# Local attention scores of a token tile: masks from two row groups, one exponential over two banks

## The chip, the cores and the metric

The kernel runs on one core of a Trainium2 chip. The metric is the time of one launch in device microseconds, as the median of several runs.

## The reference

Tokens are two sequences (B = 2) of S = 1024 with D = 128 channels. The kernel must compute one layer of two attentions, a mixture of experts beside it, and a gated sum:

```
xn = layernorm(x)
s  = xn + global_attention(rmsnorm(xn))       # 16 heads of 8, 4 key/value heads, causal
s  = s  + local_attention(rmsnorm(s))         # same heads, window WIN = 32
g  = silu(mixture_of_experts(xn))             # 8 experts, hidden 256, best 4, SwiGLU
out = x + s * g

# local attention, for query i and key j:
diff = i - j
mask = (diff >= 0) & (diff < 32)
scores = where(mask, q @ k.T / sqrt(8), -1e30)
probs  = softmax(scores);  o = probs @ v
```

The change touches the local attention alone, in the step from queries and keys to the exponentials.

## The kernel before

The program is a list of steps that `schedule()` writes out once. Every engine walks over this list and issues what it has to do in each step: TensorE the products, ScalarE the exponentials and silus, VectorE the elementwise work, SyncE the DMAs, GpSimd the constants at the start. Engines meet by counting semaphores only. The order on an engine is that of the list.

The list has three stretches. First weights and projections are prepared. Then come 72 steps `("G", u)` of the global attention: scores of 32 rows in four row groups (L676), exponentials of 1024 columns (L916), values products (L689). From about 172 us on come the steps `("F", n, half)` of the experts. Each n is one half of an expert's hidden layer for 512 tokens. TensorE makes the gate product in `half` 0 and the up product in `half` 1, each as three fp16 products of 512 columns (L815), and in `half` 1 the down product of three steps earlier in fp32 (L843, two passes). ScalarE makes the silu (L944), VectorE the rest (L1303, L1312, L1315). Gate and up results share a ring of three banks, so a later product waits for the silu or for VectorE to have read the bank (semaphores `silu_done`, `up_evacuated`). Biases of the down product are put in by L841 (8 rows, fp32), results are copied by L951 and turned back by L855.

The local attention hangs beside these steps. There are 16 token tiles `lt` of 128 tokens, in eight pairs `r`. A pair hangs its steps at `at`, `at + 2`, ... of the halves of the experts' steps: at `at` the scores `S` of its first tile and the exponentials `E` of *both* tiles, at `at + 2` the scores of its second tile, then values (L775, L780), turns and projection (L792 to L802). So ScalarE issues all exponentials of a pair one behind the other, between two silus of the experts, and exponential and silu need different tables (the rows ACT_TABLE_LOAD).

A tile has four blocks of 32 keys. For a block, TensorE writes 256 columns (4 heads of a group by 64 queries) in two products: a mask (L756), which puts a large negative number wherever a key is outside the window of a query, and the scores themselves (L758), added on top. The mask is the product of `far`, 128 x 128, a large number on the diagonal, and `outside`, 128 x 64, repeated over the four heads. Two blocks fill one bank, `LS[0]` or `LS[1]`; these are a `half` of the tile. A half is one exponential of 512 columns (L927), and the next scores in a bank wait for the exponential that read it (`local_exp_done`).

`far` and `outside` are written by GpSimd at the start, `outside` in `band_mask`.

Of the kernel before, what the change touches and what calls it, by code (L numbers as in the profile page):

```python
# [18 lines left out]
B, S, D = 2, 1024, 128  # L19
T = S // 128  # L20
H, KVH, HD = 16, 4, 8
J = H // KVH
WIN = 32
E, I = 8, 256
# [9 lines left out]
EXP_SCALE = 1.0 / (QKSCALE * QKSCALE * HD ** 0.5)  # L34
# [26 lines left out]
QW = 2 * WIN  # L61
# [18 lines left out]
def schedule():  # L80
# [35 lines left out]
    last = NU + 2  # L116
# [54 lines left out]
    u = 4  # L171
    while any(queues):
        side = sum(key[-1] in TENSOR_LOAD for key in between[u])
        queues[0:2] = sorted(queues[0:2], key=lambda q: -TENSOR_LOAD.get(q[0][-1], 0) if q else 0)
        for queue in queues:
            while queue:
                key = queue[0]
                k = key[-1]
# [14 lines left out]
    beside = [[] for _ in range(halves)]  # L193
# [5 lines left out]
    for r in range(NPAIRS):  # L199
        b, i = divmod(r, NPAIRS // B)  # L200
        at = (FIRST_LOCAL, SECOND_LOCAL)[b] + i * PAIR_HALVES
        beside[at] += [("S", 2 * r, half) for half in range(2)] + [("E", 2 * r + i, half) for i in range(2) for half in range(2)]
        beside[at + 2] += [("S", 2 * r + 1, half) for half in range(2)]
        beside[at + 5].append(("L", r, "values"))
        beside[at + 8].append(("L", r, "turn"))
        beside[at + 11].append(("L", r, "turn back"))
        beside[at + 15].append(("L", r, "project"))
# [13 lines left out]
def gated_attention_moe_kernel(nc, hidden, n1, n2, g_wq, g_kvd, g_ku, g_vu, g_wo, l_wq, l_wk, l_wv, l_wo,  # L221
# [3 lines left out]
    ACT = mybir.ActivationFunctionType  # L225
# [4 lines left out]
    with ctx:  # L230
        def sb(name, shape, dt=fp32):
            return ctx.enter_context(nc.sbuf_tensor(name, shape, dt))

        def sem(name):
            return ctx.enter_context(nc.semaphore(name))
# [44 lines left out]
        qT = qkT[:, :, 0:J, :]  # L280
        kT = qkT[:, :, J, :]
        kz = sb("kz", [128, B, BLK, KVH * WIN], fp16)
# [3 lines left out]
        far = sb("far", [128, 128], fp16)  # L286
        outside = sb("outside", [128, QW], fp16)
# [31 lines left out]
        def bank(i, n=1):  # L319
            return ps[:, i * 512:(i + n) * 512]  # L320
# [5 lines left out]
        LS = [bank(0), bank(1)]  # L326
# [5 lines left out]
        def local_p(lt):  # L332

            n = lt % 4
            at = (n % 2) * 4 * J * QW
            return P[:, n // 2, at:at + 4 * J * QW].rearrange("p (a j q) -> p a j q", a=4, j=J)
# [28 lines left out]
        s_band = sem("local_mask_written")  # L365
# [34 lines left out]
        s_ex = sem("exp_done")  # L400
        s_pv = sem("pv_done")
        s_lsc = sem("local_scores_done")
        s_lex = sem("local_exp_done")
# [130 lines left out]
        def _(pe):  # L534
# [201 lines left out]
                if u - 2 >= 0:  # L736
                    pv(u - 2)

            def local_scores(lt, half):

                b, t = divmod(lt, T)
                n = 2 * lt + half
                if n == 0:
                    pe.wait_ge(s_ex, 2 * NU)
                else:
                    pe.wait_ge(s_lex, n - 1)
                if t == 0 and half == 0:
                    pe.wait_ge(s_kz, 16 * KVH * (2 * b + 2))
                    for i in range(T):
                        pe.wait_ge(s_turn[i], 16 * (B + b + 1))  # L750
                if n == 0:
                    pe.wait_ge(s_band, 4)
                s = LS[n % 2]
                band = outside[:, :].rearrange("p (o q) -> p o q", o=1).to_broadcast([128, J, QW])
                for i in range(2):
                    nc.tensor.matmul(s[:, i * J * QW:(i + 1) * J * QW], far[:, :], band, start=True, stop=False)  # L756
                    at = t * 128 + (2 * half + i) * WIN
                    last = nc.tensor.matmul(s[:, i * J * QW:(i + 1) * J * QW], kz[:, b, 4 * t + 2 * half + i, :], qT[:, b, :, at:at + QW],  # L758
                                            start=False, stop=True)
                last.then_inc(s_lsc, 1)  # L760

            def local_pv(r):

                b, t0 = divmod(2 * r, T)
                value_bank_evacuated()
                values_out[0] = r + 1
                pe.wait_ge(s_lex, 4 * r + 4)
                if t0 == 0:
                    pe.wait_ge(s_vb[b], 16 * 16)
                o = [LO[i * LOH:(i + 1) * LOH, :].rearrange("p (j q) -> p j q", q=128) for i in range(2)]  # L770
                for kb in range(4):
                    n = QW if kb < 3 else WIN
                    for i in range(2):
                        lt, t = 2 * r + i, t0 + i
                        last = nc.tensor.matmul(o[i][:, :, kb * WIN:kb * WIN + n], vb[:, b, 4 * t + kb, :], local_p(lt)[:, kb, :, 0:n],  # L775
                                                start=kb == 0, stop=kb == 3 and t == 0, skip_group_check=True)
                for i in range(2):
                    lt, t = 2 * r + i, t0 + i
                    if t > 0:
                        last = nc.tensor.matmul(o[i][:, :, 0:WIN], vb[:, b, 4 * t - 1, :], local_p(lt - 1)[:, 3, :, WIN:QW],  # L780
                                                start=False, stop=True, skip_group_check=True)
                last.then_inc(s_lpv, 1)
# [83 lines left out]
        def _(act):  # L866
# [49 lines left out]
                        nc.scalar.activation(P[:, u % 4, part * 1024:(part + 1) * 1024], PAIR[(2 * u + part) % 3], ACT.Exp,  # L916
                                             scale=EXP_SCALE).then_inc(s_ex, 1)

            def local_job(lt, half):
                b = lt // T  # L920
                if lt == 0 and half == 0:
                    act.wait_ge(s_pv, NU)
                if lt >= 4 and half == 0:
                    act.wait_ge(s_lpv, (lt - 3) // 2 + 1)
                n = 2 * lt + half
                act.wait_ge(s_lsc, n + 1)
                nc.scalar.activation(local_p(lt)[:, 2 * half:2 * half + 2, :, :].rearrange("p a j q -> p (a j q)"), LS[n % 2],  # L927
                                     ACT.Exp, scale=EXP_SCALE).then_inc(s_lex, 1)

            def local_step(r, k):  # L930
                if k == "values":
# [37 lines left out]
        def _(pool):  # L969
            linked = [0]  # L970

            def link(ins):

                ins.then_inc(s_plink, 1)
                linked[0] += 1
                pool.wait_ge(s_plink, linked[0])
# [31 lines left out]
            link(nc.gpsimd.memset(v[:, 1, :, :, :], 0.0))  # L1008
            nc.gpsimd.memset(v[:, 1, :, :, HD:HD + 1], 1.0).then_inc(s_zero, 1)

            def band_mask():

                link(nc.gpsimd.memset(wide[:, :], 0.0))
                link(nc.gpsimd.affine_select(out=wide[:, :], in_=wide[:, :], compare_op=ALU.is_ge, fill=-FAR, base=0,
                                             pattern=[[1, 128 + WIN]], channel_multiplier=-1))
                link(nc.gpsimd.affine_select(out=wide[:, :], in_=wide[:, :], compare_op=ALU.is_ge, fill=-FAR, base=WIN - 1,
                                             pattern=[[-1, 128 + WIN]], channel_multiplier=1))
                for c in range(4):
                    nc.gpsimd.tensor_copy(outside[32 * c:32 * c + 32, :], wide[32 * c:32 * c + 32, 32 * c:32 * c + QW]).then_inc(s_band, 1)
                    pool.wait_ge(s_band, c + 1)  # L1020

            def global_step(u):
                if u == BANDED:
                    band_mask()

            steps = {"G": global_step}
# [354 lines left out]
```

## Time and profile before

| | |
|---|---|
| median of 3 runs | 376.44 us (376.31 to 376.52) |
| time of the profiled execution | 376.39 us |
| its span | 374.5 us |
| TensorE busy | 342.2 us (91%) |
| VectorE busy | 297.8 us (80%) |
| ScalarE busy | 242.4 us (65%) |
| granted TensorE clock | 1.0 of full speed |

The span is what the profile shows from first to last instruction; the time has what lies around it as well. A matmul row's time reaches from its start to its modelled end, and the next may start before that end, so what products cost in a row is read from start to start. The number in brackets at a timeline row is the idle time of the engine ahead of it, with what ended it.

### The profile page before, as it was taken

Reading aid. Unit: us, or ns where it says so; the run is one execution under the profiler, and the core shown is the slowest. Engines: PE = TensorE matmul, PEld = TensorE weight load, DVE = VectorE, ACT = ScalarE, POOL = GpSimd, SP = SyncE. Lnnn points to the kernel's source line nnn. Section 1 sums busy time; section 2 is a strip of 40 time slices with the busy share of each in tenths; the row PEclk is TensorE's granted clock in tenths of the full one; section 3 lists DMA queues with packets and bytes.
Section 4 is the critical chain, followed back from the end, with each engine's and each line's share of the span. In section 5 each row is a group of like instructions: output and inputs, shape, how many; then the busy total and the mean of one; then the engine's idle time right before and its main releaser. Section 6 shows DMA issues by size and latency. Waiting matters only on the chain.

```text
span 374.5 us, 6138 instructions
## 1 busy us (share of the span) xinstructions
PE 342.2 (91%) x2181; PEld 156.7 (42%) x2181; DVE 297.8 (80%) x715; ACT 242.4 (65%) x306; POOL 11.4 (3%) x30
## 2 busy tenths in 40 slices
PE   1888899999999999989999899999999999999995
PEld 1653233223223333224455445555445554545552
DVE  5987986787774785886999997799995986859774
ACT  1589998999989999995272453624437263463631
POOL 8400000000000000000000000000000000000000
PEclk9999999999999999999999999999999999999999
DMA  5940170002011032088202251030133510301000
GB/s 146 312 119 6 41 256 3 0 19 54 0 38 35 2 52 37 4 205 103 15 8 112 38 109 53 3 112 1 42 49 70 178 45 3 112 0 30 1 0 28
DMA packets 54429, 22.82 MB, mean 61 GB/s; under 512 B 40128, under 2 KB 50032, under 8 KB 54144
## 3 DMA queue, kind: packets, MB, share of 16 engines
q1 hardware_dynamic: 54400, 22.44, 25.0%
q8 instruction: 17, 0.28, 0.3%
q14 instruction: 12, 0.10, 0.1%
HBM read 13.16 MB, written 1.11 MB: 38 GB/s over the span
## 4 chain that ended last, share of the span: by engine, by line
PE 65%; ACT 14%; DVE 14%; issue 6%; DMA 1%; DVEq 0%; ACTq 0%
PE ps L815 16%; PE ps L689 12%; PE ps L843 11%; ACT P L916 7%; PE ps L676 5%; PE ps L631 3%; PE ps L775 3%; PE ps L704 2%; DVE P L1303 2%; ACT L944 2%; DVE P L1312 2%; PE ps L663 2%; ACT P L944 1%; PE ps L758 1%; PE ps L756 1%
## 5 line engine op out<-in xcount | busy, mean ns | idle before, releaser
L916 ACT ACTIVATE P<-ps 128x1024 f32<-128x1024 f32 x144 | 134.7, 1043 | 7.6 <-PE ps L676 7.4
L944 ACT ACTIVATE P<-ps,gub 128x512 f32<-128x512 f32 x64 | 43.2, 686 | 60.3 <-PE ps L815 59.2
L689 PE MATMUL ps<-P,v 128*32 128x512 f32 x576 | 76.3, 604 | 0.4 <-DVE oT L1273 0.2
L843 PE MATMUL ps<-P,dnT 128*128 128x512 f32 x128 | 65.5, 595 | 0.0
L1303 DVE TENSOR_SCALAR P<-ps,gub 128x512 f32<-128x512 f32 x64 | 47.7, 746 | 12.1 <-PE ps L815 12.1
L815 PE MATMUL ps<-xh,guh 128*128 128x512 f16 x128 | 48.7, 381 | 6.0 <-ACT P L944 4.4
L1312 DVE SCALAR_TENSOR_TENSOR P<-P,wb 128x512 f32<-128x512 f32 x64 | 43.7, 683 | 6.3 <-ACT P L944 6.1
L815 PE MATMUL ps<-xl,guh 128*128 128x512 f16 x128 | 48.5, 379 | 0.0
L815 PE MATMUL ps<-xh,gul 128*128 128x512 f16 x128 | 48.5, 379 | 0.0
L1315 DVE SCALAR_TENSOR_TENSOR P<-P 128x512 f32<-128x512 f32 x64 | 44.3, 692 | 2.2
L676 PE MATMUL ps<-qkT 32*128 32x512 f16 x288 | 28.5, 383 | 7.2 <-ACT P L916 7.1
L676 PEld LDWEIGHTS ps<-qkT 32*128 32x128 f16 x288 | 8.0, 90 | 57.3 <-ACT P L916 53.8
L843 PEld LDWEIGHTS ps<-P,dnT 128*128 128x128 f32 x128 | 23.9, 190 | 12.2 <-issue 2.0
L815 PEld LDWEIGHTS ps<-xh,guh 128*128 128x128 f16 x128 | 12.5, 98 | 24.9 <-issue 9.4
L927 ACT ACTIVATE P<-ps 128x512 f32<-128x512 f32 x32 | 17.4, 595 | 6.1 <-PE ps L758 6.1
L934 ACT ACTIVATE oT<-ps 128x512 f32<-128x512 f32 x8 | 4.8, 597 | 24.3 <-PE ps L780 24.3
L815 PEld LDWEIGHTS ps<-xh,gul 128*128 128x128 f16 x128 | 12.5, 98 | 15.1
L815 PEld LDWEIGHTS ps<-xl,guh 128*128 128x128 f16 x128 | 12.5, 98 | 14.4 <-issue 9.9
L689 PEld LDWEIGHTS ps<-P,v 128*32 128x32 f32 x576 | 11.5, 108 | 15.6 <-issue 10.5
L1273 DVE COPY oT<-ps 128x512 f32<-128x512 f32 x16 | 11.0, 690 | 6.7 <-PE ps L689 6.7
L756 PE MATMUL ps<-outside,far 128*128 128x256 f16 x64 | 14.8, 273 | 0.0
L758 PE MATMUL ps<-qkT,kz 128*128 128x256 f16 x64 | 14.8, 273 | 0.0
(157 smaller groups left out, 414.8 us busy)
## 6 DMA issues: line engine op xcount, KB each, us to landing
wb<-combine_rows SPq DMA_DIRECT2D x8, 1024.0 KB, 5.9
P<-_L_ffn_gate_up_proj_dram SPq DMA_DIRECT2D x4, 512.0 KB, 6.6
vb<-kz SPq DMA_DIRECT2D x2, 1024.0 KB, 5.6
xs<-in_L_attn_hidden_dram SPq DMA_DIRECT2D x4, 256.0 KB, 3.9
P<-in_L_ffn_down_proj_dram SPq DMA_DIRECT2D x1, 1024.0 KB
qkT<-stk SPq DMA_TRANSPOSE x32, 2.5
kz<-qkT SPq DMA_DIRECT2D x16, 32.0 KB, 2.0
vb<-v SPq DMA_DIRECT2D x32, 9.0 KB, 1.9
```

The costliest lines, as they stand in the source:

```text
L676: last = nc.tensor.matmul(banks[c], kT[32 * c:32 * c + 32, b, kt * 128:(kt + 1) * 128], qT[32 * c:32 * c + 32, b, :, t * 128:(t + 1) * 128 ...
L689: last = nc.tensor.matmul(OB[32 * c:32 * c + 32, :], v[:, b, kt, c, :], P[:, u % 4, c * 512:(c + 1) * 512], start=first, stop=u in ENDS)
L756: nc.tensor.matmul(s[:, i * J * QW:(i + 1) * J * QW], far[:, :], band, start=True, stop=False)
L758: last = nc.tensor.matmul(s[:, i * J * QW:(i + 1) * J * QW], kz[:, b, 4 * t + 2 * half + i, :], qT[:, b, :, at:at + QW], start=False, stop ...
L815: last = nc.tensor.matmul(RING[m % 3], w[:, 4 * e + quarter, :], src[:, b, x0:x0 + CH], start=(w, src) == (guh, xh), stop=w is gul)
L843: nc.tensor.matmul(Y, dnT[:, r, :], up[:, m % 4, :], start=False, stop=r == E * IT - 1).then_inc(s_dn, 1)
L916: nc.scalar.activation(P[:, u % 4, part * 1024:(part + 1) * 1024], PAIR[(2 * u + part) % 3], ACT.Exp, scale=EXP_SCALE).then_inc(s_ex, 1)
L927: nc.scalar.activation(local_p(lt)[:, 2 * half:2 * half + 2, :, :].rearrange("p a j q -> p (a j q)"), LS[n % 2], ACT.Exp, scale=EXP_SCALE) ...
L944: nc.scalar.activation(act_in[:, n % 4, :], RING[(2 * n) % 3], ACT.Silu, scale=ALPHA / ACC, bias=gub[:, e, i:i + 1]).then_inc(s_gs, 1)
L1303: nc.vector.tensor_scalar(up[:, n % 4, :], RING[(2 * n + 1) % 3], gub[:, e, IT + i:IT + i + 1], ACC * (1.0 + LIMIT), ALU.add, ALU.min).the ...
L1312: nc.vector.scalar_tensor_tensor(a, a, SILU_MAX, wb[:, r // IT, :], ALU.min, ALU.mult).then_inc(s_gw_, 1)
L1315: nc.vector.scalar_tensor_tensor(up[:, m % 4, :], up[:, m % 4, :], ACC * (1.0 - LIMIT), a, ALU.max, ALU.mult).then_inc(s_a, 1)
```

## The change

A tile is now one step instead of two halves. TensorE writes both banks: two masks of 512 columns, one from rows 0 to 31 into `LS[0]` and one from rows 32 to 63 into `LS[1]`, and then the four score products of 256 columns as before. It signals once, and ScalarE makes one exponential of 1024 columns over both banks. The scores of a tile wait for the whole exponential of the tile before.

For a mask of 32 rows to reach all 128 keys, `far` must hold the diagonal block of its rows in each of the four column blocks. GpSimd copies it there in `diagonal_blocks`, at the step of global unit 9, once 18 exponentials are done; `band_mask` moves ahead to unit 0. The local scores wait for seven instead of four of these steps.

```diff
--- before.py
+++ after.py
@@ -199,8 +199,8 @@
     for r in range(NPAIRS):
         b, i = divmod(r, NPAIRS // B)
         at = (FIRST_LOCAL, SECOND_LOCAL)[b] + i * PAIR_HALVES
-        beside[at] += [("S", 2 * r, half) for half in range(2)] + [("E", 2 * r + i, half) for i in range(2) for half in range(2)]
-        beside[at + 2] += [("S", 2 * r + 1, half) for half in range(2)]
+        beside[at] += [("S", 2 * r)] + [("E", 2 * r + i) for i in range(2)]
+        beside[at + 2].append(("S", 2 * r + 1))
         beside[at + 5].append(("L", r, "values"))
         beside[at + 8].append(("L", r, "turn"))
         beside[at + 11].append(("L", r, "turn back"))
@@ -736,27 +736,27 @@
                 if u - 2 >= 0:
                     pv(u - 2)
 
-            def local_scores(lt, half):
+            def local_scores(lt):
 
                 b, t = divmod(lt, T)
-                n = 2 * lt + half
-                if n == 0:
+                if lt == 0:
                     pe.wait_ge(s_ex, 2 * NU)
+                    pe.wait_ge(s_band, 7)
                 else:
-                    pe.wait_ge(s_lex, n - 1)
-                if t == 0 and half == 0:
+                    pe.wait_ge(s_lex, lt)
+                if t == 0:
                     pe.wait_ge(s_kz, 16 * KVH * (2 * b + 2))
                     for i in range(T):
                         pe.wait_ge(s_turn[i], 16 * (B + b + 1))
-                if n == 0:
-                    pe.wait_ge(s_band, 4)
-                s = LS[n % 2]
-                band = outside[:, :].rearrange("p (o q) -> p o q", o=1).to_broadcast([128, J, QW])
-                for i in range(2):
-                    nc.tensor.matmul(s[:, i * J * QW:(i + 1) * J * QW], far[:, :], band, start=True, stop=False)
-                    at = t * 128 + (2 * half + i) * WIN
-                    last = nc.tensor.matmul(s[:, i * J * QW:(i + 1) * J * QW], kz[:, b, 4 * t + 2 * half + i, :], qT[:, b, :, at:at + QW],
-                                            start=False, stop=True)
+                for half in range(2):
+                    rows = slice(32 * half, 32 * half + 32)
+                    band = outside[rows, :].rearrange("p (o q) -> p o q", o=1).to_broadcast([32, 2 * J, QW])
+                    nc.tensor.matmul(LS[half], far[rows, :], band, start=True, stop=False, skip_group_check=True)
+                for half in range(2):
+                    for i in range(2):
+                        at = t * 128 + (2 * half + i) * WIN
+                        last = nc.tensor.matmul(LS[half][:, i * J * QW:(i + 1) * J * QW], kz[:, b, 4 * t + 2 * half + i, :], qT[:, b, :, at:at + QW],
+                                                start=False, stop=True, skip_group_check=True)
                 last.then_inc(s_lsc, 1)
 
             def local_pv(r):
@@ -764,7 +764,7 @@
                 b, t0 = divmod(2 * r, T)
                 value_bank_evacuated()
                 values_out[0] = r + 1
-                pe.wait_ge(s_lex, 4 * r + 4)
+                pe.wait_ge(s_lex, 2 * r + 2)
                 if t0 == 0:
                     pe.wait_ge(s_vb[b], 16 * 16)
                 o = [LO[i * LOH:(i + 1) * LOH, :].rearrange("p (j q) -> p j q", q=128) for i in range(2)]
@@ -916,16 +916,13 @@
                         nc.scalar.activation(P[:, u % 4, part * 1024:(part + 1) * 1024], PAIR[(2 * u + part) % 3], ACT.Exp,
                                              scale=EXP_SCALE).then_inc(s_ex, 1)
 
-            def local_job(lt, half):
-                b = lt // T
-                if lt == 0 and half == 0:
+            def local_job(lt):
+                if lt == 0:
                     act.wait_ge(s_pv, NU)
-                if lt >= 4 and half == 0:
+                if lt >= 4:
                     act.wait_ge(s_lpv, (lt - 3) // 2 + 1)
-                n = 2 * lt + half
-                act.wait_ge(s_lsc, n + 1)
-                nc.scalar.activation(local_p(lt)[:, 2 * half:2 * half + 2, :, :].rearrange("p a j q -> p (a j q)"), LS[n % 2],
-                                     ACT.Exp, scale=EXP_SCALE).then_inc(s_lex, 1)
+                act.wait_ge(s_lsc, lt + 1)
+                nc.scalar.activation(local_p(lt).rearrange("p a j q -> p (a j q)"), bank(0, 2), ACT.Exp, scale=EXP_SCALE).then_inc(s_lex, 1)
 
             def local_step(r, k):
                 if k == "values":
@@ -1008,6 +1005,14 @@
             link(nc.gpsimd.memset(v[:, 1, :, :, :], 0.0))
             nc.gpsimd.memset(v[:, 1, :, :, HD:HD + 1], 1.0).then_inc(s_zero, 1)
 
+            def diagonal_blocks():
+
+                for n, (g, lo, hi) in enumerate(((0, 1, 4), (1, 0, 1), (1, 2, 4))):
+                    rows = slice(32 * g, 32 * g + 32)
+                    nc.gpsimd.tensor_copy(far[rows, 32 * lo:32 * hi].rearrange("p (c k) -> p c k", k=32),
+                                          far[rows, rows].rearrange("p (o k) -> p o k", o=1).to_broadcast([32, hi - lo, 32])).then_inc(s_band, 1)
+                    pool.wait_ge(s_band, 5 + n)
+
             def band_mask():
 
                 link(nc.gpsimd.memset(wide[:, :], 0.0))
@@ -1021,6 +1026,9 @@
 
             def global_step(u):
                 if u == BANDED:
+                    pool.wait_ge(s_ex, 2 * u)
+                    diagonal_blocks()
+                if u == 0:
                     band_mask()
 
             steps = {"G": global_step}
```

On TensorE the scores of the first tile of pair 1 (`S` at `at`, ahead of the next up product) stood as follows before, L756 being the mask and L758 the scores:

```order
622 L815 MATMUL ps<-xh,gul 128x512
623 L756 MATMUL ps<-outside,far 128x256 [waits local_exp_done]
624 L758 MATMUL ps<-qkT,kz 128x256
625 L756 MATMUL ps<-outside,far 128x256
626 L758 MATMUL ps<-qkT,kz 128x256
627 L756 MATMUL ps<-outside,far 128x256 [waits local_exp_done]
628 L758 MATMUL ps<-qkT,kz 128x256
629 L756 MATMUL ps<-outside,far 128x256
630 L758 MATMUL ps<-qkT,kz 128x256
631 L815 MATMUL ps<-xh,guh 128x512 [waits silu_done]
```

In the changed kernel the same place, where L754 is the mask, reads:

```order
612 L815 MATMUL ps<-xh,gul 128x512
613 L754 MATMUL ps<-outside,far 128x512 [waits local_exp_done]
614 L754 MATMUL ps<-outside,far 128x512
615 L758 MATMUL ps<-qkT,kz 128x256 x4
616 L815 MATMUL ps<-xh,guh 128x512 [waits silu_done]
```

Eight products became six, both masks stand ahead of all scores, and one wait is left, at the head. The second tile of the pair changes in the same way.

On ScalarE the exponentials of pair 2, between the silus of the experts (L944), stood as follows before:

```order
187 L944 ACTIVATE P<-ps,gub 128x512 [waits act_done,gate_done] x2
188 L927 ACT_TABLE_LOAD [waits local_scores_done]
189 L927 ACTIVATE P<-ps 128x512 [waits local_pv_done]
190 L927 ACTIVATE P<-ps 128x512 [waits local_scores_done]
191 L927 ACTIVATE P<-ps 128x512 [waits local_scores_done,local_pv_done]
192 L927 ACTIVATE P<-ps 128x512 [waits local_scores_done]
193 L944 ACT_TABLE_LOAD [waits act_done]
194 L944 ACTIVATE P<-ps,gub 128x512 [waits gate_done]
```

In the changed kernel the exponentials are L925 and the silus L941:

```order
187 L941 ACTIVATE P<-ps,gub 128x512 [waits act_done,gate_done] x2
188 L925 ACT_TABLE_LOAD [waits local_scores_done]
189 L925 ACTIVATE P<-ps 128x1024 [waits local_pv_done]
190 L925 ACTIVATE P<-ps 128x1024 [waits local_scores_done,local_pv_done]
191 L941 ACT_TABLE_LOAD [waits act_done]
192 L941 ACTIVATE P<-ps,gub 128x512 [waits gate_done]
```

Four exponentials became two; both table loads stay, at the same places between the silus.

## Rows read from the trace of the kernel before

**Rows 1.** The page: busy time by engine, and GpSimd in 40 slices.
```profile
PE 342.2 (91%) x2181; PEld 156.7 (42%) x2181; DVE 297.8 (80%) x715; ACT 242.4 (65%) x306; POOL 11.4 (3%) x30
...
POOL 8400000000000000000000000000000000000000
```

**Rows 2.** TensorE's waits, 170 us to the end: total, times, longest.
```profile
PE ps L815 <- ACT P L944: 4.4, 7, 0.6
PE ps L815 <- DVE P L1303: 1.6, 2, 1.0
PE ps L841 <- ACT yT L951: 0.6, 1, 0.6
```

**Rows 3.** Timeline, pair 1: start, us, engine, line, operation, idle time before it.
```profile
210.60 0.39 PE L815 MATMUL ps<-xh,guh 128*128 128x512 f16 x1 [1.04 <-DVE P L1303]
...
211.26 0.27 PE L756 MATMUL ps<-outside,far 128*128 128x256 f16 x1
...
212.14 0.38 PE L815 MATMUL ps<-xh,guh 128*128 128x512 f16 x1
...
213.46 1.08 ACT L927 ACTIVATE P<-ps 128x512 f32<-128x512 f32 x2
...
214.74 0.27 PE L756 MATMUL ps<-outside,far 128*128 128x256 f16 x1
...
215.37 1.09 ACT L927 ACTIVATE P<-ps 128x512 f32<-128x512 f32 x2 [0.82 <-PE ps L758]
...
218.51 0.39 PE L815 MATMUL ps<-xh,guh 128*128 128x512 f16 x1 [0.59 <-ACT P L944]
```

**Rows 4.** Chain of work that ended last, after pair 1: start, us, what.
```profile
217.77 0.70 ACT P L944
...
219.33 0.86 PE ps L843 x2
```

**Rows 5.** The page, costliest groups: count, busy us, mean ns, idle before.
```profile
L916 ACT ACTIVATE P<-ps 128x1024 f32<-128x1024 f32 x144 | 134.7, 1043 | 7.6 <-PE ps L676 7.4
...
L676 PE MATMUL ps<-qkT 32*128 32x512 f16 x288 | 28.5, 383 | 7.2 <-ACT P L916 7.1
...
L927 ACT ACTIVATE P<-ps 128x512 f32<-128x512 f32 x32 | 17.4, 595 | 6.1 <-PE ps L758 6.1
```

**Rows 6.** Timeline, TensorE: two places where the rows of its products change.
```profile
105.62 0.40 PE L676 MATMUL ps<-qkT 32*128 32x512 f16 x4 [0.20 <-ACT P L916]
105.95 0.33 PE L704 MATMUL ps<-k,oT 128*128 128x128 f32 x1
...
178.96 0.38 PE L815 MATMUL ps<-xl,guh 128*128 128x512 f16 x1
179.18 0.38 PE L815 MATMUL ps<-xh,gul 128*128 128x512 f16 x1
179.49 1.12 PE L841 MATMUL ps<-wT,dnb 8*128 8x512 f32 x2
180.54 0.70 PE L843 MATMUL ps<-P,dnT 128*128 128x512 f32 x1
```

**Rows 7.** Timeline, pair 4.
```profile
282.58 0.27 PE L756 MATMUL ps<-outside,far 128*128 128x256 f16 x1
...
283.49 1.28 ACT L927 ACT_TABLE_LOAD   x1
...
284.78 1.08 ACT L927 ACTIVATE P<-ps 128x512 f32<-128x512 f32 x2
...
285.61 0.27 PE L756 MATMUL ps<-outside,far 128*128 128x256 f16 x1
```

**Rows 8.** Stretch 189 to 212 us by engine; timeline behind pair 0.
```profile
189.00:212.00 23.00, 21.37 (x107) 10.97 (x106) 22.32 (x46) 10.57 (x15) 0.00 (x0) 1.00 0.12 47
...
195.76 1.26 ACT L944 ACTIVATE P<-ps,gub 128x512 f32<-128x512 f32 x2
...
198.38 0.69 DVE L1312 SCALAR_TENSOR_TENSOR P<-P,wb 128x512 f32<-128x512 f32 x1
```

## The prediction

> **What bounds the kernel now.** I read the page first: TensorE has matmuls in flight for 91% of the span [rows 1]. That alone does not say what an edit inside the last stage is worth, so I took the waits of TensorE from 170 us on, where the local scores lie. It waits seven times for the silu of ScalarE (L944), 4.4 us in all, twice for VectorE (L1303), 1.6 us, and once for the copy of yT (L951), 0.6 us [rows 2]. Everything else there is back to back. Looking at where these waits stand in time, there is one by ScalarE in each of the eight pairs of token tiles (I number them 0 to 7): seven before an L815 and, in pair 6, one before L841.
>
> The timeline of pair 1 shows how the wait comes about [rows 3]. TensorE runs the local scores of the first tile from 211.26 us. ScalarE loads the exponential's table, runs the two exponentials of the first tile (213.46), then sits idle for 0.82 us until the first half of the second tile's scores is done, and starts its exponentials at 215.37. Then come the table load for silu and the silu, and only that silu lets TensorE go on at 218.51, after 0.59 us of idleness. So in a pair the path is: TensorE up to the *first half* of the second tile's scores, then ScalarE to the silu, then TensorE. What TensorE does after that first half is covered by the 0.59 us. The chain of work that ended last passes over the same silu (217.77) and on over TensorE (219.33) [rows 4].
>
> **The change part by part.** I call the tiles of a pair first and second.
>
> *Masks on TensorE.* Before, a tile has four masks and four score products of 256 columns, which start 0.11 us apart: from 211.26 to the L815 at 212.14 the eight take 0.88 us [rows 3]. After, two masks of 512 columns use 32 rows each, rows 0 to 31 and 32 to 63, and write two banks. The nearest row is L676: products of 32 rows and 512 columns in four row groups; 288 of them at a mean of 383 ns have a busy time of only 28.5 us, which is 72 groups of four at 0.396 us [rows 5]. So products of different row groups run side by side, and I take both masks together at the spacing of one of 512 columns, 0.22 us (L815 to L815, 179.18 less 178.96 [rows 6]). The bound from above is two one after the other, 0.44 us, the cost of the four masks now.
>
> *Going from 128 rows to 32 and back.* The trace of before has no fp16 mask of 32 rows beside products of 128 rows, but it has other changes of the array's division. L815 (128 rows) at 179.18 is followed by L841 (8 rows) at 179.49: 0.31 us where the next L815 would have come after 0.22. L676 at 105.62 is followed by L704 (128 rows) at 105.95: 0.33 instead of 0.22 [rows 6]. That is 0.09 and 0.11 us beyond the columns; I charge 0.10 for each change, two a tile, four a pair. The bound below is 0, if fp16 masks don't pay it. The bound above is 0.19: from L841's start at 179.49 to L843's at 180.54 pass 1.05 us [rows 6], where the same two passes of L843 fill 0.86 [rows 4]. I keep to 0.10, since it is what both pure changes show, and the 1.05 holds a second load of weights too. The Trainium skill says on the page "TensorEngine Tiling (Array Packing)", section Key Properties, that "Changing tiling mode (not just tile) drains the TensorE"; the trace agrees, with 0.09 and 0.11 us. It is the rule that speaks against this change: by the packing of row groups alone (the page "TensorE: Matmul & The Clock Gate", Part 3, starts them about 4 ns apart) the masks would only get cheaper.
>
> *First tile.* After: 0.10 + 0.22 + 0.10 + 4 x 0.11 = 0.86 us against 0.88: -0.02 on the path. The packing wins 0.22 and two changes of division eat 0.20.
>
> *Second tile.* Its exponential now waits for both banks. Before, ScalarE started 0.63 us after the tile's first mask (214.74 to 215.37 [rows 3]). After: 0.10 + 0.22 + 0.10, then the last of four score products starts 3 x 0.11 us later and lasts 0.27 [rows 3], and 0.03 to 0.04 as before for the release: 1.05 us. That is +0.42.
>
> *The exponential.* Two of 512 columns back to back take 1.08 us [rows 3]; one of 1024 columns in L916 takes 1043 ns [rows 5]. That is -0.04, although the sum of the two separate durations, 2 x 595 ns [rows 5], would have promised -0.15: they overlap already.
>
> *The rest of the second tile* on TensorE lies under its wait for the silu, which grows from 0.59 to about 0.95 us.
>
> A pair therefore costs -0.02 + 0.42 - 0.04 = +0.36 us where ScalarE's chain is the path. Does the delay reach the end? Behind the silu stand L815, the down products, the local values product and all of the next pair, back to back. Seven pairs show the wait for the silu, 4.4 us / 7 = 0.63 each, and pair 6 the one of 0.6 for the copy of yT, which stands behind the same exponentials [rows 2]. Pair 0 is the exception: from 189 to 212 us VectorE is busy for 22.32 of 23 us [rows 8], TensorE waits for it 1.04 us at 210.60 [rows 3], and the silu of pair 0 is needed by VectorE only at 198.38, when it has ended at 197.02 at the latest [rows 8]. A delay there is lost in that slack. Pair 3 has the other wait for VectorE, 1.6 - 1.0 = about 0.5 us [rows 2], but there VectorE itself had stood idle for a silu a few us before, so it passes the delay of pair 2 on. Seven pairs: 7 x 0.36 = 2.5 us.
>
> *One semaphore for both banks.* The second tile's scores now wait for the whole exponential of the first, and behind them on TensorE stands the up product that VectorE and the ring wait for. Before they waited for its first half. In pair 1 the exponential ends at 213.46 + 1.04 = 214.50, ahead of 214.74 [rows 3]; pairs 2, 3, 5, 6 and 7 have at least as much room. In pair 4 there is none. Its first tile's scores start at 282.58 and the exponential's table is loaded at 283.49 [rows 7]; the load waits for the scores too, now for all of them, 282.58 + 1.05 = 283.63, so it starts 0.14 later. The exponential starts at 284.78 + 0.14 and ends at 285.96. The second tile's scores, which started at 285.61 [rows 7], would start at 285.71 with the change of division; they now start about 0.1 behind the exponential, at 286.06: +0.35. In the other pairs the load comes later as well, by up to 0.3, and the exponential then ends just ahead of the scores. Pair 0 is as pair 4, and its slack takes it up.
>
> *GpSimd.* Its mask steps move a few us earlier or stay where they are, and three copies into `far` wait for eighteen exponentials. It is busy for 11.4 us in 30 instructions, all in the first two of 40 slices [rows 1], and eighteen exponentials of 1.04 us are over long before half of the span, where the local scores begin. All of the global attention hides this; uncovered, three copies at 11.4 / 30 = 0.38 would be 1.1 us. Cost 0.
>
> **The sum.** 2.5 + 0.35 = +2.9 us. The profiled execution took 376.39 us, beside a median of 376.44 for the runs shown. 376.4 + 2.9 = **379.3 us**.
>
> **The rivals.**
> 1. *The masks run one after the other.* Each tile then costs 0.22 more, both on the path: +0.43 a pair, 7 pairs, 3.0 us more: 382.3. Against it stands L676, which writes the same pairs of banks in the same manner [rows 5]; for it only that each mask here is one product and not part of four.
> 2. *Not slower: the changes of division cost these fp16 masks nothing.* One mechanism: the switch. Four times 0.10 a pair go, 0.36 - 0.40 = -0.04; seven pairs -0.3 us, against the wait in pair 4 of 0.3: 376.4. By the skill's page on the array's clock and packing (Part 3, named above) the time would come out so. It decides for no change once a switch is under 0.03 us (28 switches on the path, 0.75 us). The two rows at 0.10 speak against it [rows 6]; that none of them is this very pair of products speaks for it.
> 3. *The delay is partly taken up* by slack that I read as passed on (pair 3, where VectorE is busy, and pair 2 after the projections of VectorE): two pairs less, 7 x 0.36 becomes 5 x 0.36: 378.6.
> 4. *Faster.* The first tile's saving of 0.22 us would have to count and the second's gate not, that is, TensorE and not ScalarE sets the pair: 16 tiles at -0.02 would still be only -0.3 us, and with free switches 16 x 0.22 = 3.5 less: 372.9. The seven waits for the silu speak against it [rows 2].
>
> **How the numbers follow.** What a measurement of this kernel can tell from no change is about 0.2%, 0.75 us. My forecast with rival 3 as its lower part has 0.76 (own range 377.9 to 380.4), rival 1 has 0.08, rival 2 0.12, rival 4 0.04. The range: switches at 0.14, half way to their upper bound, give 28 x 0.04 = 1.1 us more, 380.4; at 0.05, half way to the lower, 1.4 us less, 377.9. To leave no more than 2 in 10 outside, I go from 376.9 to 380.9. Faster by over 0.2%: 0.05; within: 0.12; slower: 0.83.
>
> **What the profile of the changed kernel would show.** Right: the two masks of a tile start a few ns apart; the step from L815 to the first mask and from the masks to L758 is 0.1 us longer than the columns need; the second tile's exponential starts about 1.05 us after its first mask; an exponential lasts 1.04; TensorE waits about 0.95 us for the silu in each pair, with about 7 us in all instead of 4.4; the scores of pair 4's second tile wait for the exponential. The wait for VectorE near 210.6 shrinks by 0.4 to 0.7 with pair 0 absorbed. Wrong: masks 0.22 apart (rival 1), steps with no excess (rival 2), a wait of the silu that stays at 0.6, or a wait that now ends with GpSimd.

## The result, and the profile after

The changed kernel took 380.0 us in the median of four runs (379.13, 379.14, 380.85, 381.14), against 376.45 us before: a ratio of 1.0098, with a 95% interval of 1.0074 to 1.0122. In six more runs (below) it took 379.29 us, ratio 1.0079 (1.0067 to 1.0092). It is slower: by 2.7 us in a lower group of its runs and by 4.3 to 4.7 in an upper one, whose mean granted clock is lower and which the last experiment takes up. The profiled execution, 379.13 us with a span of 377.4 us, is of the lower group, and all readings here are from it.

The page has about as much work for TensorE as before (341.0 us against 342.2) and a little less for ScalarE (241.6 against 242.4); the exponential of 1024 columns takes 1025 ns:

```profile
PE 341.0 (90%) x2149; PEld 150.0 (40%) x2149; DVE 297.9 (79%) x715; ACT 241.6 (64%) x290; POOL 12.1 (3%) x33
...
L925 ACT ACTIVATE P<-ps 128x1024 f32<-128x1024 f32 x16 | 16.4, 1025 | 9.3 <-PE ps L758 9.2
```

TensorE's waits from 170 us on (total, times, longest) show where the time went. They answer to [rows 2]: the wait for the silu went from 4.4 to 7.1 us in the same seven places, that for the copy of yT from 0.6 to 1.0, and a new one for the exponentials stands at the mask (L754). The wait for VectorE fell from 1.6 to 1.0.

```profile
PE ps L815 <- ACT P L941: 7.1, 7, 1.0
PE ps L841 <- ACT yT L948: 1.0, 1, 1.0
PE ps L815 <- DVE P L1311: 1.0, 2, 0.5
PE ps L754 <- ACT P L925: 0.6, 2, 0.3
```

The timeline of pair 1 answers to [rows 3]. TensorE and ScalarE, start, duration, and idle time with what ended it:

```profile
210.64 0.39 PE L815 MATMUL ps<-xh,guh 128*128 128x512 f16 x1 [0.44 <-DVE P L1311]
...
211.08 0.38 PE L815 MATMUL ps<-xh,gul 128*128 128x512 f16 x1
...
211.40 0.39 PE L754 MATMUL ps<-outside,far 32*128 32x512 f16 x2
...
211.72 0.61 PE L758 MATMUL ps<-qkT,kz 128*128 128x256 f16 x4
...
212.16 0.38 PE L815 MATMUL ps<-xh,guh 128*128 128x512 f16 x1
...
213.50 1.03 ACT L925 ACTIVATE P<-ps 128x1024 f32<-128x1024 f32 x1
...
214.54 0.38 PE L815 MATMUL ps<-xh,gul 128*128 128x512 f16 x1
...
214.85 0.39 PE L754 MATMUL ps<-outside,far 32*128 32x512 f16 x2
...
215.18 0.61 PE L758 MATMUL ps<-qkT,kz 128*128 128x256 f16 x4
...
215.82 1.02 ACT L925 ACTIVATE P<-ps 128x1024 f32<-128x1024 f32 x1 [1.30 <-PE ps L758]
...
218.91 0.39 PE L815 MATMUL ps<-xh,guh 128*128 128x512 f16 x1 [0.96 <-ACT P L941]
```

Read it from start to start. The last L815 ahead of the masks starts at 211.08, the masks at 211.40: 0.32 us where L815 to L815 takes 0.22. The masks to L758: 211.72 - 211.40 = 0.32, again 0.10 beyond one mask's columns, although two masks ran. So both masks ran at the same time, and each change of the array's division (from products of 128 rows to products of 32, or back) took 0.10 us. From 214.85 the second tile's exponential starts 0.97 us later, at 215.82. Counted from the last L815 before the tile, which takes in the first change too, that is 215.82 - 214.54 = 1.28 us. Before, the same L815 started at 214.52 and the exponentials at 215.37 [rows 3], 0.85 us later, so the chain is longer by 0.43. TensorE goes on at 218.91, after 0.96 us of idleness instead of 0.59. The row of before from which its 0.85 us are counted:

```profile
214.52 0.38 PE L815 MATMUL ps<-xh,gul 128*128 128x512 f16 x1
```

All 32 masks are alike (minimum, median, maximum in ns), and the pair of masks above takes 0.39 us for both:

```profile
L754 PE MATMUL ps<-outside,far x32: 384/384/385, 189.8 to 352.0; 32*128 32x512 f16 x32
```

Pair 4 has in addition what the prediction said of the single semaphore. The table load waits for all of the first tile's scores, and the second tile's masks wait 0.30 us for the exponential:

```profile
283.78 0.39 PE L754 MATMUL ps<-outside,far 32*128 32x512 f16 x2
...
284.79 1.28 ACT L925 ACT_TABLE_LOAD   x1 [0.22 <-PE ps L758]
...
286.08 1.02 ACT L925 ACTIVATE P<-ps 128x1024 f32<-128x1024 f32 x1
...
287.16 0.39 PE L754 MATMUL ps<-outside,far 32*128 32x512 f16 x2 [0.30 <-ACT P L925]
...
291.27 0.39 PE L815 MATMUL ps<-xh,guh 128*128 128x512 f16 x1 [1.02 <-ACT P L941]
```

And the stretch of pair 0, which answers to [rows 8], is as full for VectorE as before (22.31 us of 23):

```profile
189.00:212.00 23.00, 21.29 (x101) 9.89 (x100) 22.31 (x46) 10.42 (x13) 0.00 (x0) 1.00 0.17 47
```

I set the place where TensorE goes on after the silu (in pair 6: after the copy of yT) beside the same place of before, pair by pair. All of it comes from the two timelines:

| place | before, us | after, us | later by | added |
|---|---|---|---|---|
| pair 0 | 196.50 | 197.26 | 0.76 | 0.76 |
| L815 behind VectorE | 210.60 | 210.64 | 0.04 | -0.72 |
| pair 1 | 218.51 | 218.91 | 0.40 | 0.36 |
| pair 2 | 243.44 | 244.19 | 0.75 | 0.35 |
| pair 3 | 264.88 | 265.98 | 1.10 | 0.35 |
| pair 4 | 289.44 | 291.27 | 1.83 | 0.73 |
| pair 5 | 310.17 | 312.36 | 2.19 | 0.36 |
| pair 6 | 329.39 | 331.93 | 2.54 | 0.35 |
| pair 7 | 353.20 | 356.10 | 2.90 | 0.36 |

The span is 2.9 us longer, and this is all of it (the launches of the two profiled executions are 2.7 us apart). GpSimd's three copies cost nothing; they take 0.81 us in all and are done at 45 us, while the first local mask starts at 189.8:

```profile
44.23 0.81 POOL L1012 COPY far<-far 32x96 f16<-32x96 f16 x3 [30.39 <-ACT P L916]
```

### The profile page after: what moved, and what is told of

It is laid out like the page before. It is cut to its first block, busy times and chain, and to the rows that moved or that the text cites. A ratio compares the mean times of both kernels' runs of the same rounds, so it can differ in the third digit from the quotient of the medians.

```text
span 377.4 us, 6062 instructions
## 1 busy us (share of the span) xinstructions
PE 341.0 (90%) x2149; PEld 150.0 (40%) x2149; DVE 297.9 (79%) x715; ACT 241.6 (64%) x290; POOL 12.1 (3%) x33
## 4 chain that ended last, share of the span: by engine, by line
PE 63%; DVE 17%; ACT 11%; issue 7%; DMA 1%; DVEq 0%; ACTq 0%
PE ps L815 16%; PE ps L689 12%; PE ps L843 10%; ACT P L916 7%; PE ps L676 5%; PE ps L631 3%; PE ps L775 3%; PE ps L704 2%; DVE P L1311 2%; PE ps L758 2%; DVE P L1320 2%; PE ps L663 2%; ACT L941 2%; ACT P L941 1%; PE ps L754 1%
## 5 line engine op out<-in xcount | busy, mean ns | idle before, releaser
L916 ACT ACTIVATE P<-ps 128x1024 f32<-128x1024 f32 x144 | 134.8, 1044 | 7.5 <-PE ps L676 7.4
L941 ACT ACTIVATE P<-ps,gub 128x512 f32<-128x512 f32 x64 | 43.3, 687 | 59.6 <-PE ps L815 58.4
L815 PE MATMUL ps<-xh,guh 128*128 128x512 f16 x128 | 48.7, 380 | 8.0 <-ACT P L941 7.1
L815 PE MATMUL ps<-xl,guh 128*128 128x512 f16 x128 | 48.5, 379 | 0.0
L815 PE MATMUL ps<-xh,gul 128*128 128x512 f16 x128 | 48.5, 379 | 0.0
L815 PEld LDWEIGHTS ps<-xh,guh 128*128 128x128 f16 x128 | 12.5, 98 | 26.8 <-ACT P L941 10.5
L925 ACT ACTIVATE P<-ps 128x1024 f32<-128x1024 f32 x16 | 16.4, 1025 | 9.3 <-PE ps L758 9.2
L815 PEld LDWEIGHTS ps<-xh,gul 128*128 128x128 f16 x128 | 12.5, 98 | 15.1
L815 PEld LDWEIGHTS ps<-xl,guh 128*128 128x128 f16 x128 | 12.5, 98 | 14.4 <-issue 9.9
L1159 DVE TENSOR_TENSOR qk<-ps,rs 128x320 f32<-128x320 f32 x16 | 7.8, 487 | 8.1 <-PE ps L631 8.0
L775 PE MATMUL ps<-P,vb 128*64 128x256 f32 (+1 forms) x128 | 13.9, 359 | 0.0
```

Source lines behind the costliest of these rows:

```text
L815: last = nc.tensor.matmul(RING[m % 3], w[:, 4 * e + quarter, :], src[:, b, x0:x0 + CH], start=(w, src) == (guh, xh), stop=w is gul)
L925: nc.scalar.activation(local_p(lt).rearrange("p a j q -> p (a j q)"), bank(0, 2), ACT.Exp, scale=EXP_SCALE).then_inc(s_lex, 1)
L941: nc.scalar.activation(act_in[:, n % 4, :], RING[(2 * n) % 3], ACT.Silu, scale=ALPHA / ACC, bias=gub[:, e, i:i + 1]).then_inc(s_gs, 1)
```

## The experiments

Each kernel ran beside the kernel before, which took 376.2 to 377.0 us in 20 more runs. Where the runs of a kernel fall into two groups, the lower one is compared with the lower one of the changed kernel, 379.13 to 379.40 us.

### The masks alone

Row groups as in the change, but each half of a tile with its own signal, now inside the loop over halves, and its own exponential, as before (the counts that TensorE waits for follow):

```diff
-                last.then_inc(s_lsc, 1)
+                    last.then_inc(s_lsc, 1)
...
-                nc.scalar.activation(local_p(lt)..., bank(0, 2), ACT.Exp, ...)
+                nc.scalar.activation(local_p(lt)[:, 2 * half:2 * half + 2, ...]..., LS[n % 2], ACT.Exp, ...)
```

> The masks of two row groups stay, but each half of a tile has its own signal and its own exponential of 512 columns again. Theory (the row groups gain nothing, since two changes of the array's division eat them; the late gate of the joined exponential costs): the second tile's exponential starts 0.22 us earlier than in the changed kernel and the two halves take 1.08 us instead of 1.02, so a pair costs +0.19 over before and not +0.36; with pair 4 at +0.44, 378.0 us. Rival (the whole loss is the joined exponential, the masks are a gain): 376.4 or below. Rival (the loss is the masks' alone): 379.1 as the changed kernel.

It took 378.18 us (four runs from 377.83 to 378.19, two at 379.50 and 379.56), ratio 1.0055 (1.0039 to 1.0071). The second tile of pair 1:

```profile
215.12 0.39 PE L754 MATMUL ps<-outside,far 32*128 32x512 f16 x2
...
215.88 1.09 ACT L927 ACTIVATE P<-ps 128x512 f32<-128x512 f32 x2 [1.02 <-PE ps L758]
```

The exponential follows the first mask after 0.76 us instead of 0.97, and the pair of exponentials takes 1.09. The theory's 378.0 holds: the median of the lower four is 378.04. So the loss has two parts. About 1.6 us come with the masks of this form, both ahead of all scores and with two changes of division, and about 1.2 more with the joined exponential and its single signal.

### The exponential alone

One exponential and one signal, but masks of all 128 rows, and `far` left as it was (the copies on GpSimd and the wait for them go too):

```diff
-                    rows = slice(32 * half, 32 * half + 32)
-                    band = outside[rows, :]....to_broadcast([32, 2 * J, QW])
-                    nc.tensor.matmul(LS[half], far[rows, :], band, ...)
+                    band = outside[:, :]....to_broadcast([128, 2 * J, QW])
+                    nc.tensor.matmul(LS[half], far[:, :], band, ...)
```

> One exponential of 1024 columns and one signal as in the changed kernel, but the masks use all 128 rows (two products of 512 columns) and there is no change of the array's division. Theory: 2 x 0.22 + 4 x 0.11 = 0.88 us a tile where the changed kernel has 0.10 + 0.22 + 0.10 + 0.44 = 0.86, so the same time as the changed kernel within 0.3 us, 379.2 in its lower group. Rival (changes of division cost more than the spacing of products shows, say 0.05 each more): 28 x 0.05 = 1.4 us faster than the changed kernel, 377.8. Rival (the masks of row groups are a gain): slower, 382.

It took 379.48 us (four runs from 379.39 to 379.49, two at 381.16 and 381.20), ratio 1.0093 (1.0076 to 1.0110). That is 0.1 to 0.3 us over the changed kernel. So two packed masks and two changes of division are worth the same as two masks in full, within 0.02 us a tile, and the row groups have no share in the loss: it is as large without them. What loses is the order and the signal, that is, both masks ahead of the first half's scores and one exponential that waits for both halves. In the rows the masks take 0.43 us (215.20 - 214.77) and start 0.22 us after the L814 ahead of them, without an excess, and the exponential starts at 215.84, 0.02 us from where the changed kernel has it:

```profile
214.77 0.59 PE L753 MATMUL ps<-outside,far 128*128 128x512 f16 x2
...
215.20 0.60 PE L757 MATMUL ps<-qkT,kz 128*128 128x256 f16 x4
...
215.84 1.02 ACT L924 ACTIVATE P<-ps 128x1024 f32<-128x1024 f32 x1 [1.31 <-PE ps L757]
```

### Both masks from the same rows

```diff
-                    rows = slice(32 * half, 32 * half + 32)
+                    rows = slice(0, 32)
```

> The changed kernel with both masks of a tile taken from rows 0 to 31 instead of 0 to 31 and 32 to 63 (the two row groups hold the same numbers, so the result is the same). The changes of the array's division stay two a tile. Theory: two row groups run side by side and one doesn't, so the masks take 0.44 us or, if the second one's weights are not loaded under the first, up to 0.54, instead of 0.22; 14 tiles on the path give 3.1 to 4.5 us over the changed kernel's 379.2: 382.3 to 383.7. Rival (the masks are bound elsewhere, row groups save nothing): 379.2.

One run took 382.11 us and three 383.76 to 383.78; the ratio is 1.018 (1.016 to 1.0199). The lower group is one run only, but the timeline says the same: from the masks to L758 pass 0.53 us instead of 0.32, so the second mask's 0.22 is paid when its rows are those of the first.

```profile
215.02 0.60 PE L754 MATMUL ps<-outside,far 32*128 32x512 f16 x2
...
215.55 0.61 PE L758 MATMUL ps<-qkT,kz 128*128 128x256 f16 x4
...
216.20 1.02 ACT L925 ACTIVATE P<-ps 128x1024 f32<-128x1024 f32 x1 [1.73 <-PE ps L758]
```

Fourteen tiles by 0.21 are 2.9 us, and 379.14 + 2.9 = 382.0. The weights of the second mask cost nothing extra, and the 382.11 us lie just below the lower of the theory's two ends. The other three runs reach its upper end for another reason, the granted clock (last experiment). This shows that the row groups do what they are for.

### Bank by bank, four changes of division

```diff
                     nc.tensor.matmul(LS[half], far[rows, :], band, start=True, stop=False, skip_group_check=True)
-                for half in range(2):
                     for i in range(2):
```

> The changed kernel with mask and scores written bank by bank, so that each mask stands alone: four changes of the array's division a tile instead of two, and no mask beside another. Theory (a change costs 0.10 us): 4 x 0.10 + 2 x 0.22 + 4 x 0.11 = 1.28 us a tile instead of 0.86; 14 tiles give 5.9 us, and pair 0 no longer fits in its slack of 0.44 us, +0.4: 385.5. Rival (changes cost nothing, the masks alone count): 14 x 0.22 = 3.1 us, 382.3.

The four runs took 385.25, 386.95, 387.14 and 388.69 us at mean clocks of 0.998, 0.992, 0.993 and 0.989; the ratio over all of them is 1.028 (1.0252 to 1.0309). The run at nearly full clock is the profiled one, and it is 0.25 us below the 385.5 of the theory. Its second tile in pair 1 prices every step:

```profile
215.23 0.38 PE L814 MATMUL ps<-xh,gul 128*128 128x512 f16 x1
...
215.54 0.38 PE L754 MATMUL ps<-outside,far 32*128 32x512 f16 x1
...
215.86 0.39 PE L757 MATMUL ps<-qkT,kz 128*128 128x256 f16 x2
...
216.18 0.38 PE L754 MATMUL ps<-outside,far 32*128 32x512 f16 x1
...
216.50 0.39 PE L757 MATMUL ps<-qkT,kz 128*128 128x256 f16 x2
...
216.73 0.38 PE L814 MATMUL ps<-xh,guh 128*128 128x512 f16 x1
```

215.23 to 215.54 to 215.86 to 216.18 to 216.50: four steps of 0.31, 0.32, 0.32 and 0.32 us, each 0.09 to 0.10 over its 0.22 us of columns, in both directions. The last step to L814 has no change and takes 0.23. This prices the fp16 pair of products that the trace of before could not show, and it agrees with the rule that the page "TensorEngine Tiling (Array Packing)" of the Trainium skill has in Key Properties, a drain at each change of tiling mode. The rows show what a change costs and not the drain itself.

### The second tile's scores earlier

The path that the prediction read in [rows 3] has an idle ScalarE of 0.82 us in it. If that reading is right, the place of this step in the order is worth more than the form of the masks. In the kernel before, one edit:

```diff
-        beside[at + 2] += [("S", 2 * r + 1, half) for half in range(2)]
+        beside[at + 1] += [("S", 2 * r + 1, half) for half in range(2)]
```

> The kernel before with one edit: the second tile's scores stand one half step earlier, ahead of the next gate product. Theory (in a pair the path runs over the first half of the second tile's scores, and ScalarE idles 0.82 us for them): the second exponentials start about 0.6 us earlier in pairs 1, 2, 3, 5, 6 and 7 and about 0.25 in pair 4, TensorE's waits for the silu nearly vanish, 6 x 0.6 + 0.25 = 3.9 us less: 372.6. Rival (TensorE is the bound and waits for the first exponential instead, because the scores reach the bank before it is read): the waits only move, 376 to 377.

It took 372.77 us (372.51 to 372.91, four runs), ratio 0.990 (0.9887 to 0.9912): faster than both kernels. In pair 1 the second exponentials start at 214.81 instead of 215.37:

```profile
213.51 1.09 ACT L927 ACTIVATE P<-ps 128x512 f32<-128x512 f32 x2
...
214.16 0.28 PE L756 MATMUL ps<-outside,far 128*128 128x256 f16 x1
...
214.81 1.09 ACT L927 ACTIVATE P<-ps 128x512 f32<-128x512 f32 x2 [0.21 <-PE ps L758]
```

Behind 170 us TensorE no longer waits for a silu, nor at L841 for the copy of yT; the waits of L815 for VectorE are as before, and those at the mask come to 0.6 us:

```profile
PE ps L815 <- DVE P L1303: 1.6, 2, 1.0
PE ps L756 <- ACT P L927: 0.6, 2, 0.3
```

The same edit in the changed kernel:

> The changed kernel with the second tile's scores one half step earlier, the edit that took 3.7 us off the kernel before. Theory: the scores now wait for the whole exponential of the first tile (until 214.6 in pair 1, 0.34 us of idle TensorE) and the second exponential for all of the scores (0.97 after the first mask), so the second exponential starts only 0.25 us earlier than in the changed kernel; 378 us, and 5 us over the kernel before with the same edit. Rival (the edit is worth the same in both kernels): 375.5.

It took 378.40 us (378.35 to 378.46), ratio 1.0051 (1.0038 to 1.0065). The edit is worth 0.7 to 0.8 us there and 3.7 in the kernel before; the theory had 378 us, and the rival, the same worth in both, is out. The masks of the second tile now wait for the whole exponential of the first, and the second exponential for all scores; the wait is split between the mask (4.7 us in eight) and the silu (2.5 us in seven):

```profile
213.38 1.02 ACT L925 ACTIVATE P<-ps 128x1024 f32<-128x1024 f32 x1
...
214.46 0.39 PE L754 MATMUL ps<-outside,far 32*128 32x512 f16 x2 [0.30 <-ACT P L925]
...
215.43 1.02 ACT L925 ACTIVATE P<-ps 128x1024 f32<-128x1024 f32 x1 [1.02 <-PE ps L758]
```

```profile
PE ps L754 <- ACT P L925: 4.7, 8, 0.9
PE ps L815 <- ACT P L941: 2.5, 7, 0.4
```

With the better order the two kernels are 5.6 us apart instead of 2.7, where the theory had 5.

### The upper group of runs

The changed kernel again:

> The changed kernel once more, to see how its time spreads. In the first four runs two took 379.13 and 379.14 us at a mean granted clock of 0.998 and 0.999, and two took 380.85 and 381.14 at 0.995 and 0.994. Theory: the longer waits of TensorE, about 1 us in each pair, now and then let its clock fall in one stretch; then the runs split again into a group near 379.1 and one some 1.7 to 2.0 us above, each of the upper group with a lower mean clock. Rival: the four runs were scatter, then the times lie evenly around 380.0 with no tie to the clock.

Five runs lay from 379.14 to 379.40 us at mean clocks of 0.998 and 0.999, one at 380.76 and 0.994. So the theory of two groups holds. With the first four runs three of ten are above, 1.6 to 2.0 us over 379.14. The profile is of the upper one. Stretches of it (length; busy TensorE, its loads, VectorE, ScalarE and GpSimd; then the granted clock, DMA share, GB/s):

```profile
330.00:333.00 3.00, 1.99 (x8) 0.60 (x6) 1.21 (x2) 2.70 (x3) 0.00 (x0) 1.00 0.00 0
333.00:333.50 0.50, 0.50 (x1) 0.19 (x2) 0.00 (x0) 0.49 (x2) 0.00 (x0) 0.75 0.00 0
333.50:336.50 3.00, 3.00 (x9) 1.48 (x8) 1.39 (x2) 0.89 (x2) 0.00 (x0) 0.50 0.00 0
336.50:337.00 0.50, 0.50 (x3) 0.24 (x2) 0.00 (x0) 0.17 (x1) 0.00 (x0) 0.84 0.00 0
337.00:340.00 3.00, 3.00 (x25) 1.66 (x22) 2.04 (x3) 0.52 (x1) 0.00 (x0) 1.00 0.00 0
```

From about 333.2 to 336.7 us the clock is at 1.2 GHz instead of 2.4. TensorE had just stood idle for 1.01 us in pair 6 and then run the two products of 8 rows (L841); the down product behind them takes 1.76 us instead of 1.12, and an L815 0.63 instead of 0.38:

```profile
331.85 1.12 PE L841 MATMUL ps<-wT,dnb 8*128 8x512 f32 x2 [1.01 <-ACT yT L948]
...
332.90 1.76 PE L843 MATMUL ps<-P,dnT 128*128 128x512 f32 x2
...
335.30 0.63 PE L815 MATMUL ps<-xh,guh 128*128 128x512 f16 x1
```

The profile of the kernel with both masks from the same rows, of its upper group too, has the clock at half from about 336.3 to 339.7 us, in the same place of the program: behind an L841 that also waited 1.01 us, at the end of the down product. So I changed this one place:

```diff
-        beside[at + 2].append(("S", 2 * r + 1))
+        beside[at + (1 if r == 6 else 2)].append(("S", 2 * r + 1))
```

> The changed kernel with the second tile's scores one half step earlier in pair 6 only. The profile of one of the slower runs of the changed kernel shows the granted clock at half from 333.2 to 336.7 us, right after TensorE stood idle for 1.01 us in pair 6. Here that one wait becomes two, about 0.75 and 0.55 us with products between. Theory (that wait is where the clock falls): no run lies some 1.6 us above the others; all near 379.1. Rival (any of the pairs can do it): about a third of the runs still lie near 380.9. Six runs can only hint at it: at one in three, none of six would come by chance once in eleven.

All five runs lay from 379.00 to 379.03 us; ratio 1.0068 (1.0055 to 1.0080). The waits of the other pairs are as they were, but pair 6 has two of 0.50 and 0.37 us, apart from one another (0.75 and 0.55 had been expected):

```profile
329.22 0.39 PE L754 MATMUL ps<-outside,far 32*128 32x512 f16 x2 [0.50 <-ACT P L925]
...
331.82 1.12 PE L841 MATMUL ps<-wT,dnb 8*128 8x512 f32 x2 [0.37 <-ACT yT L948]
```

That fits the theory, and so do the kernels with the earlier scores in every pair: none of their eight runs lay above. It is not proof: the rate of the upper group in the changed kernel is three in ten, and none of five comes by chance once in six. Over all four kernels in which this product of 8 rows waits 1.01 us, 11 of 24 runs are above (3 of 10, 2 of 6, 3 of 4, 3 of 4); at that rate none of five would come once in 21, an estimate that takes the rate as the same in all. That the fall *can* sit in pair 6 two profiles show; that it never sits elsewhere, no run shows, and the 388.69 us of the bank by bank kernel, 3.4 us over its lowest, would need two such falls.

## Why the prediction was right

The profiled execution took 379.13 us against the forecast of 379.3, and the median of the first four runs is 380.0, inside the range of 376.9 to 380.9. The mechanism is the one forecast; that the median is 0.7 us over the forecast has a cause that the prediction did not have (below). By its steps:

- *The path of a pair* (first half of the second tile's scores, exponentials, table, silu, TensorE): right. The kernel before with earlier scores shows it directly, 3.7 us less as ScalarE's 0.82 us of idleness falls to 0.21. "Everything else there is back to back" left out two waits of L855, 0.59 us at 232.22 for VectorE and 0.47 at 369.63 for ScalarE; both are as long in the changed kernel, so they pass the delay on and change nothing in the sum.
- *Masks side by side*: right. 0.32 us from the masks to the scores, 0.53 when the rows are the same. Rival 1 falls.
- *0.10 us for a change of division*: right, 0.09 to 0.10 in four places of one tile, in fp16. Rival 2 falls.
- *First tile -0.02*: 211.26 to 212.14 before, 0.88; after, 211.08 + 0.22 = 211.30 to 212.16, 0.86.
- *Second tile +0.42*: +0.43. The sign given for it, "about 1.05 us after its first mask", was miscounted: the 1.05 holds the 0.10 of the change ahead of the mask. From the mask itself the sum is 0.95, and the trace has 0.97.
- *Exponential -0.04*: mis-sized by a little. I took the 1043 ns of L916, and this one takes 1025, so it is -0.06. It is why a pair adds 0.35 or 0.36 us with the second tile at +0.43.
- *Pair 0 absorbed*: right but for 0.04 us. Its 0.76 us are down to that at 210.64, and the wait for VectorE fell from 1.04 to 0.44. Pair 3 passes the delay of pair 2 on, with the same 0.53 us of wait for VectorE. Rival 3 falls.
- *Pair 4, +0.35 over the others*: 0.73 less 0.36, that is +0.37.
- *GpSimd*: nothing, as said.
- *Rival 4*: TensorE does not set the pair. In the order where it does, with the earlier scores, the change costs 5.6 us, so the rival would have been wrong there too: the joined signal then makes TensorE wait.

What the prediction did not have is the granted clock. It took the growing waits as idle time alone, each at its own length, and gave no term for products that run at the lower clock behind one. One profile shows such products, and three of ten runs, by their mean clocks and times, had them, for 1.6 to 2.0 us. The term was missing from the sum and from the range's reasons, and the first median is over the forecast because of it: two of its four runs were such. That this median still lies inside the range is in part luck, since the margin up to 380.9 was made for dearer changes of division, and two of the three runs of the upper group lie at 380.85 and 381.14, at its end and beyond it.

## What to carry to other kernels

Packing products into row groups saves columns but costs 0.10 us at each change of the array's division; for two masks of 512 columns between full-height products the two cancel, so by these numbers packing pays only where it saves more than 0.20 us of columns between two changes. Before joining two operations into one, ask what the first half releases: here two exponentials back to back already overlapped (1.08 us against 1.02), while the joined one started 0.21 us later than two with signals of their own (0.97 us after the first mask against 0.76) and held both banks. The rest of the 0.43 us came with the masks: by the two changes of division or, with masks of 128 rows, by the columns of the second half's mask ahead of the first half's scores. Where an engine stands idle between two pieces of a chain, the place of the step in the order is the first thing to move; here it was worth 3.7 us with one number changed.

## What the runs showed that I had not expected

A wait of TensorE of 1.01 us, with two products of 8 rows behind it, was followed in two profiles and not in others by about 3.4 us at 1.2 GHz, and the changed kernel's upper runs are 1.6 to 2.0 us longer. The kernel with the masks alone, whose wait there is 0.86 us, had two runs of six with a mean clock as low (0.993 and 0.994), 1.3 to 1.7 us above its others; no profile shows where. The kernel before, with a wait of 0.64 us there, stayed within 376.2 to 377.0 us, although it waits 1.04 us at 210.60 [rows 3], ahead of products of 128 rows. So the length of one wait does not decide alone, and what does, the 8 rows behind it or something else in that place, no run here separates. For a measurement it means that a few more tenths of idleness can come with a loss of several times their length in part of the runs: the median of the first four runs lay 0.7 us over that of the next six.
